# A graph layer with counted and gathered neighbours: the prologue reordered, a clear cut in three, two more sub-blocks counted

### Which function is being tuned?

```python
h = jnp.maximum(_layernorm(x, axis=-1), 0.0)                        # x: 6250 x 128, f32
agg_src = jax.ops.segment_sum(h[src], dst, num_segments=N_NODES)    # 100000 edges
agg_edge = jax.ops.segment_sum(edge_attr, dst, num_segments=N_NODES)
z = jnp.concatenate([h, agg_src, agg_edge], axis=1) @ W.T + b       # W: 128 x 384
out = x + jax.nn.relu(z)
```

### What does the change do?

In the main loop: the columns to be cleared are cleared in three pieces of 8 columns, ahead of the copies of tiles 1, 2 and 3, instead of in one piece of 24 ahead of tile 4. ScalarE loads the next step's words (positions of tiles) after the last tile of a step instead of before tile 6. The apply products start at slot 3 of 30 instead of slot 2, and the copy of a turned group follows tile 4 instead of tile 2. `COUNTED` alternates 3, 2 to the end, where the last four steps had 2 each: 65 sub-blocks are counted instead of 63, and 91 gathered instead of 93.

In the prologue: ScalarE takes the root of a chunk after the ReLU of the chunk before it, VectorE computes its scales one chunk earlier, ScalarE zeroes half of `acc[:, 1]`, the last three copies of ids come after the last chunk, and no edge rows are loaded ahead of the last stores of the table.

```diff
-IDS_COPIED_AT = {2: (0, 1), 5: (2, 3), 6: (4, 5)}
+IDS_COPIED_AT = {2: (0, 1), 5: (2,)}
+IDS_COPIED_LAST = (3, 4, 5)
-EVEN_FROM = STEPS - 4
-COUNTED = tuple(3 - i % 2 if i < EVEN_FROM else 2 for i in range(STEPS))
+COUNTED = tuple(3 - i % 2 for i in range(STEPS))
+CLEAR_AT = (1, 2, 3)
+CLEAR_W = 2 * SLACK // len(CLEAR_AT)
-FIRST_EDGES = 3
-TURNED_AT = 2
-APPLY_FROM, APPLY_TO = 2, (SPS - 1) * J
+TURNED_AT = 4
+APPLY_FROM, APPLY_TO = 3, (SPS - 1) * J
...
             for c in range(NCH):
-                if c == NCH - 1:
-                    sp.wait_ge(ids_t, 6)
-                    for n in range(FIRST_EDGES):
-                        load_edges(n)
                 sp.wait_ge(parts_ready, c + 1)
...
             sp.wait_ge(flag_ready, 1)
+            sp.wait_ge(ids_t, 6)
...
-                    if n >= FIRST_EDGES:
-                        load_edges(n)
+                    e0 = sub_at(n)[0] * SUB
+                    sp.dma_start(edge_rows[:, n % ESLOTS, :], edge[e0:e0 + SUB, :].rearrange("(p j) f -> p (j f)", j=J)
+                                 ).then_inc(edges_in[n % ESLOTS], 16)
...
+            act.activation(acc[:, 1, ACCW // 2:], eps[:, 0:1].to_broadcast([P, ACCW - ACCW // 2]), ACT.Copy, scale=0.0
+                           ).then_inc(acc_zero, 1)
...
             for c in range(NCH):
-                if c + 1 < NCH:
-                    root(c + 1)
                 act.wait_ge(scale_ready, c + 1)
                 for t in range(*CHUNKS[c]):
                     last = act.activation(h[:, t, :], h[:, t, :], ACT.Relu, bias=shift[:, t:t + 1], scale=rstd[:, t:t + 1])
                 last.then_inc(h_ready, 1)
+                if c + 1 < NCH:
+                    root(c + 1)
...
             second_part(NCH - 1)
+            for n in IDS_COPIED_LAST:
+                copy_ids(n)
...
-                def clear(i):
-
-                    n = TILES[i]
-                    act.activation(counts[:, i % 2, :, CLEAR[n]:NC[n]], eps[:, 0:1].unsqueeze(2).to_broadcast([P, HI, 2 * SLACK]),
+                def clear(i, piece):
+
+                    at = CLEAR[TILES[i]] + piece * CLEAR_W
+                    act.activation(counts[:, i % 2, :, at:at + CLEAR_W], eps[:, 0:1].unsqueeze(2).to_broadcast([P, HI, CLEAR_W]),
                                    ACT.Copy, scale=0.0).then_inc(cleared, 1)
...
                     if c == CLEARED_AT:
-                        act.wait_ge(cleared, i + 1)
+                        act.wait_ge(cleared, len(CLEAR_AT) * (i + 1))
...
                     for c in range(TILES[i]):
-                        if c == CLEARED_AT:
-                            clear(i)
-                        if c == CLEARED_AT + 2 and i + 1 < STEPS:
+                        if c in CLEAR_AT:
+                            clear(i, CLEAR_AT.index(c))
+                        copy_counts(i, c, words)
+                        if c == TILES[i] - 1 and i + 1 < STEPS:
                             words_next = offsets(i + 1)
-                        copy_counts(i, c, words)
...
-            link(dve.memset(acc[:, 1, :], 0.0))
+            link(dve.memset(acc[:, 1, 0:ACCW // 2], 0.0))
...
             moments(0)
+            scales(0)
             for c in range(NCH):
                 if c + 1 < NCH:
                     moments(c + 1)
-                scales(c)
+                if c > 1:
+                    third_part(c - 2)
+                if c + 1 < NCH:
+                    scales(c + 1)
                 for f in between.get(c, ()):
                     f()
-                if c > 1:
-                    third_part(c - 2)
```

More of the change, by code:

```diff
@@ L80 @@
 CLEARED_AT = 4
+CLEAR_AT = (1, 2, 3)
+CLEAR_W = 2 * SLACK // len(CLEAR_AT)
+assert CLEAR_W * len(CLEAR_AT) == 2 * SLACK
 assert all((CLEARED_AT + 1) * (CW - 1) < v for v in CLEAR.values())
@@ L377, in _ @@
             with sp.If(general):
-                sp.wait_ge(edges_in[0], 16)
                 def load(step, n, g_in):
@@ L662, in far_steps @@
                 link(dve.tensor_tensor(offs, tiles, tiles[:, :, 0:1].to_broadcast([1, STEPS, SPS * J]), ALU.subtract))
-                for k, steps in ((0, slice(0, EVEN_FROM, 2)), (1, slice(1, EVEN_FROM, 2)), (EVEN_FROM, slice(EVEN_FROM, STEPS))):
-                    n = TILES[k]
-                    dve.tensor_scalar(offs_far[:, 0, steps], offs[:, steps, n - 1], float(NC[n] - CW - SLACK), None, ALU.subtract)
+                for k, n in enumerate(TILES):
+                    if k < 2:
+                        dve.tensor_scalar(offs_far[:, 0, k::2], offs[:, k::2, n - 1], float(NC[n] - CW - SLACK), None, ALU.subtract)
                 dve.scalar_tensor_tensor(out=offs_far[:, 2, :], in0=iota_i[0:1, 0:STEPS], scalar=float(STEP_NODES), in1=packed[:, :, 0],
@@ L715, in _ @@
             dve.wait_ge(flag_ready, 1)
-            dve.wait_ge(acc_zero, 1)
+            dve.wait_ge(acc_zero, 2)
             dve.wait_ge(iota_done, 3)
```

### Where does the old version spend its time?

One profiled execution on the slowest core, in us unless ns is written; L12 is line 12 of the kernel. 1 busy time (PEld: TensorE's weight loads), 2 busy tenths in 40 slices (PEclk: granted clock), 3 DMA queues, 4 the chain that ended last, 5 costly groups with the idle time before them and its releaser, 6 DMA issues.

```text
span 679.3 us, 22609 instructions
## 1 busy us (share of the span) xinstructions
PE 600.4 (88%) x7946; PEld 548.6 (81%) x7946; DVE 377.9 (56%) x1444; ACT 300.5 (44%) x434; POOL 472.3 (70%) x483
## 2 busy tenths in 40 slices
PE   0773799999999999989999999899899899998796
PEld 0332698888998988989889889889789799898696
DVE  7864635655655655656556564654664554645332
ACT  2992514545444435454454453433444443444140
POOL 7302777777777777777777777777777777777760
PEclk9886569999999999999999999989999899999699
DMA  9246466677556565565666665565565565765521
GB/s 246 53 151 208 130 207 201 182 223 225 161 170 172 172 191 159 165 187 169 170 170 173 190 173 163 156 192 155 158 168 179 144 188 173 195 173 175 155 70 35
DMA packets 84510, 114.27 MB, mean 168 GB/s; under 512 B 24023, under 2 KB 56799, under 8 KB 84395
## 3 DMA queue, kind: packets, MB, share of 16 engines
q1 hardware_dynamic: 61541, 65.86, 32.5%
q0 software_dynamic: 22384, 45.86, 24.7%
q10 hardware_dynamic: 470, 1.06, 0.6%
HBM read 104.74 MB, written 8.00 MB: 166 GB/s over the span
## 4 chain that ended last, share of the span: by engine, by line
PE 62%; ACT 12%; issue 7%; POOL 6%; DVE 6%; DVEq 4%; DMA 2%; ACTq 1%; POOLq 0%; SPq 0%
PE apply_ps L1035 20%; PE win_ps L1002 20%; PE count_ps L1020 11%; POOL gathered L478 6%; ACT counts L570 5%; PE win_ps L1008 5%; ACT counts L555 3%; ACT h L520 2%; DVE counts L808 2%; DVEq L780 2%; PE turn_ps L946 2%; DMA h<-x 1%; PE turn_ps L947 1%; PE turn_ps L948 1%; DVEq L808 1%
## 5 line engine op out<-in xcount | busy, mean ns | idle before, releaser
L478 POOL DMA_INDIRECT gathered<-h_table,gather_idx x465 | 452.3, 973 | 174.3 <-issue 169.1
L570 ACT CAST counts<-count_ps 128x600 f32 (+1 forms) x315 | 224.5, 713 | 348.4 <-PE count_ps L1020 334.4
L1035 PE MATMUL apply_ps<-counts,parts 128*128 128x95 bf16 (+1 forms) x3822 | 287.1, 214 | 10.8 <-DVE acc L793 4.8
L1035 PEld LDWEIGHTS apply_ps<-counts,parts 128*128 128x128 bf16 x3822 | 242.5, 101 | 35.8 <-issue 10.7
L1002 PE MATMUL win_ps<-hot,edge_rows 128*128 128x64 f32 x1560 | 258.7, 283 | 0.9 <-DVE acc L793 0.9
L1002 PEld LDWEIGHTS win_ps<-hot,edge_rows 128*128 128x128 f32 x1560 | 222.7, 200 | 4.2 <-issue 1.0
L808 DVE TENSOR_TENSOR counts<-counts,count_ps 128x50 f32 x289 | 108.7, 376 | 192.2 <-ACT counts L570 176.5
L1020 PE MATMUL count_ps<-hot_code,hot_lo 128*128 128x325 bf16 x630 | 145.6, 314 | 29.4 <-DVE counts L808 19.0
L775 DVE TENSOR_SCALAR hot_code<-iota_h,code_t 128x650 bf16<-128x650 f16 x315 | 126.6, 402 | 0.1
L774 DVE TENSOR_SCALAR hot_lo<-iota_h,lo_t 128x128 bf16<-128x128 f16 x315 | 83.5, 265 | 6.7 <-PE count_ps L1020 6.6
L1008 PE MATMUL win_ps<-hot,gathered 128*128 128x64 bf16 x1395 | 81.0, 196 | 5.7 <-DMA gathered<-h_table,gather_idx 5.6
(11 more groups left out here) (114 smaller groups left out, 211.7 us busy)
## 6 DMA issues: line engine op xcount, KB each, us to landing
edge_rows<-edge_attr SPq DMA_DIRECT2D x156, 320.0 KB
gathered<-h_table,gather_idx POOLq DMA_INDIRECT x465
h_table<-parts SPq DMA_DIRECT2D x5, 768.0 KB
h<-x SPq DMA_DIRECT2D x4, 768.0 KB, 5.9
out<-h SPq DMA_DIRECT2D x12, 256.0 KB
h<-x SPq DMA_DIRECT2D x5, 512.0 KB, 9.8
h_table<-parts SPq DMA_DIRECT2D x1, 576.0 KB
edge_rows<-dst ACTq DMA_DIRECT2D x1, 390.0 KB
```

What stands on the lines that cost most here:

```text
L478: pool.indirect_dma_start(gathered[:, slot, j, :], None, h_dram, bass.IndirectOffsetOnAxis(ap=gather_idx[:, g, j:j + 1], axis=0)).then_inc ...
L570: act.copy(o.rearrange("p (a q) w -> p a q w", a=2), count_ps[:, 2 * (k % 2):2 * (k % 2) + 2, 0:HALF].rearrange("p a (q w) -> p a q w", w= ...
L1035: last = pe.matmul(apply_ps[:, 0:n], parts[:, m // PARTS, m % PARTS, :], counts[:, i % 2, m // PARTS, 0:n], start=m == 0, stop=m == NT * P ...
```

### What were the times without the change?

| what | value |
|---|---|
| time, median of 3 runs | 680.6 us (680.45 to 682.05) |
| the profiled execution's own time, its span | 681.06 us, 679.3 us |
| busy: PE / PEld / DVE / ACT / POOL | 600.4 / 548.6 / 377.9 / 300.5 / 472.3 us |
| mean granted TensorE clock | 0.948 of full |
| first ReLU of the chain begins | 14.31 us |
| first count product of the main loop in the chain | 62.06 us |
| chain that ended last: PE / ACT / issue / POOL / DVE | 62% / 12% / 7% / 6% / 6% |

### What did the forecast say?

The prediction took TensorE to bound the main loop, with GpSimd's gathers close behind. From 680.6 us it added 6.8 (counting) and subtracted 13 (join waits), 2 (word load, apply) and 2.5 (prologue): 669.9, predicted as 670 us, range 661 to 679.

### Faster or slower?

The edit saved 1.7% of the run time.

| | time, median | ratio to before |
|---|---|---|
| before | 680.53 us (678.99 to 682.05, 4 runs) | |
| after | 668.71 us (668.47 to 670.67, 4 runs) | 0.9828, 95% interval 0.981 to 0.9845 |

The change makes the kernel 1.7% faster, 11.8 us. The span of the profiled execution went from 679.3 to 667.0 us.

A forecast was written before the change was run, and what follows sets the result against it.

The forecast's parts named there:

- ten gathers fewer: Main loop: GpSimd loses 10 gathers, 12.8 us of its stream, so it can't hold the loop back near the end.
- TensorE sets the pace of the main loop: Main loop: TensorE is busy 162.42 of the 170 us from 170 to 340 and waits for gathered rows only 5.6 us.
- nearly balanced: Main loop: TensorE's stream and GpSimd's gathers, one each 1.28 us, are nearly equal, so neither may grow alone.
- Counting costs TensorE 6.8 us: Main loop, two further counted sub-blocks: count tiles add 2.8 us, fewer row products save 0.9, applying wide counts adds 4.9.
- 13 of the 19 us of waits for the join come back, and about 2 from word load and apply: Main loop: clear pieces fit between tiles and return 13 us of TensorE's join waits; word load and later apply about 2.
- A piece takes 0.5 us: ScalarE's clear in the main loop: each piece, a third of the elements, takes some 0.5 us, an estimate.
- The prologue gives 2.5 us: Prologue: an earlier first ReLU and later edge loads that leave the table's stores free gain about 2.5 us, an estimate.
- The later edge loads: Prologue: they leave the table's stores free; in the slower case they delay the first product by some 3 us.
- The other side: Slower case, 685 us: join waits move to other tiles, edge loads delay the first product, added TensorE work counts fully; slower 0.13.

The follow-up runs named there:

- the loop parts alone: Three-piece clear, word load at the end of a step, later apply and later turned copy on the kernel before, without counting or prologue: 682.22 us, 1.002.

### Why was the prediction right, and where it was wrong?

**The main cause.** The kernel before had two limits some 10 us apart: GpSimd's gathers, started one behind the other every 1.28 us from 63 to 656 us, set the end, and TensorE, with its stalls, was about 10 us faster. Leaving ten gathers out and changing nothing else took it to 0.9858 of its time, 9.7 us faster. The change shortens the stream by ten gathers and starts it 5.2 us earlier; the two more counted sub-blocks that this needs cost TensorE 16.4 us (the difference between the kernel with them and the one that only leaves ten gathers out), and the clear in three pieces gives 15.3 us back (the finished kernel with the clear put back in one piece took 685.9 us). No part does it alone: the counting alone was 6.7 us slower (1.0099), the loop parts alone changed nothing (1.002), the new prologue alone gave 2.9 us (0.9958); together they gave 11.8 us. The finished kernel isn't free of the gathers either: four stretches of its chain between 215 and 398 us are gathers, and only from there to the end is no gather in it. How much more the loop's parts would give if the gathers were faster there, no run shows.

**The total** was forecast at 670 us and measured at 668.7. That it came so near is in part luck: two errors of nearly the same size cancel. The price of counting was 9.6 us too small (6.8 against 16.4), and the gain of 9.7 us that ten gathers fewer bring by themselves stood in the sum at nothing.

**"TensorE sets the pace of the main loop"** is the step that failed. It was true of the chain from 120 to 600 us, but not of the end: the last gather started at 655.9 us, and the chain behind 600 us was gathers one after another up to it. TensorE's waits for rows, 5.6 us, were read as slack of the gathers. They were three waits between 600 and 640 us, the mean granted clock from 632 to 644 us was 0.57, and they hid that a gain on TensorE would turn into exactly this wait. With the loop parts alone that wait rose from 5.6 to 20.4 us and the time stayed. The prediction wrote that the streams were "nearly balanced" and that ten gathers fewer would keep GpSimd from holding the loop back, which is right, but its sum gave that term no value and added the others as if each stood alone.

**Counting costs TensorE 6.8 us.** Counting alone made the kernel 6.7 us slower, and the agreement is chance: with it went ten gathers, which by themselves are worth 9.7 us. The full price is 16.4 us. The sum had only the products in it. Missing were the waits of ten more tiles for the join, 24.5 us with the counting against 18.4 without it at equal gathers. These 6.1 and the 6.8 us of products are about the 12.5 us between the spans of the two traces (687.5 and 675.0 us). The rest, up to 16.4, is clock as far as the runs show it: the trace at 675.0 us is of the slowest execution of the kernel that leaves ten gathers out, and two others had a span of 668 us at a mean clock of 0.961 in place of 0.952, which is 6.3 us less of full clock missing.

**13 of the 19 us of waits for the join come back, and about 2 from word load and apply.** In time the loop parts gave 17.6 us with 65 sub-blocks counted, 15.3 of it from the clear, so the size was close; the 2.3 us left to word load and apply are within the noise. The mechanism was half right. The wait for the join fell by 2.2 us only, from 19.0 to 16.8 us (from 26.0 us with the clear in one piece). More came from the clock, up to 11.8 us of full clock between the two traces: with one piece five waits were 1.6 to 1.8 us long, in the steps in which VectorE finishes output between copy and join, and behind each of them the granted clock stood at 0.50, the 1.2 GHz level of the two, for 3 to 7 us; with pieces the longest is 1.3 us, and no low stretch lies behind one. The Trainium skill ("TensorE: Matmul & The Clock Gate", Part 1: The HAM clock gate) says that the array's clock is gated by how busy the engine has recently been, and that two states are to be seen, 1.2 and 2.4 GHz. The trace agrees: the slices of a microsecond inside the stretch show 0.50, never less, and in the kernel before it begins after TensorE was idle for 1.7 us.

**A piece takes 0.5 us.** It took 678 ns. A third of the elements took 52% of the time of the whole (1,297 ns), so the three cost ScalarE 0.74 us more in each step. That cost nothing, because ScalarE mostly waits for TensorE's counts (316.5 us in all).

**The prologue gives 2.5 us.** With the new prologue alone the kernel was 2.9 us faster (1.6 to 4.2). In the finished kernel the first ReLU began at 11.41 us instead of 14.31, the first count product at 59.03 instead of 62.06 us. The later edge loads did become the last wait ahead of it, 9.1 us for `edge_rows`, but no loss shows: the ReLU began 2.9 us earlier and the first count product 3.0 us.

**The other side** was put at 685 us, for the case that the stalls at the join stay. That is what the kernel after took with the clear put back in one piece: 685.9 us. The number is met by chance too, as it was reckoned with 6.8 us for the counting, which cost 16.4.

### What carries over to other kernels?

Where an engine and a queue of transfers are balanced, relieving the one that doesn't set the end shows nothing until the other is relieved as well: look at when the last transfer starts and whether its stream ever paused, not only at how long the engine waited for it. Experiments that undo one part at a time from the finished kernel then find worth that the same part, added alone to the old one, doesn't show. A single long wait of TensorE can cost more than its length, where the clock falls behind it (1.6 to 1.8 us here), and several short ones may not (1.3 us here). So cut the longest piece of work that stands between it and its input, even if the pieces cost more in total.

### What did the runs show of the hardware that was not expected?

- In the kernel before, in before with the counting alone, and in after with the clear in one piece, TensorE waited 13 times for 1.6 to 1.8 us for the join after 120 us. Behind 11 of them the granted clock stood at 0.50 for 3 to 7 us, beginning during the wait or up to 2 us after it. Behind after's four waits of 1.28 to 1.31 us it stayed at 1.00. The length of one wait doesn't decide alone: with the counting on before, the clock also fell at 304 us, where no wait was that long.
- The instruction that starts a gather of 128 rows took 946 to 947 ns in the median, with 0.30 us of issue to the next, whatever else ran: 133 to 135 of them from 170 to 340 us in every kernel. In the kernel before the last one's rows landed 4.29 us after its start.
- The copy of 1,200 zeros per partition by ScalarE took 1,297 ns, that of 400 zeros 678 ns, where in proportion it would have been 432.
